# Feed-forward rows turned one chunk later with a bias behind the norm, and causal output rows added behind the first maximum

## What was changed

In F the turn of batch 1's normed rows moves behind one more chunk. The bias row of the experts becomes an item of its own; for batch 1 it stands behind the statistics (and so behind GpSimd's root) of D's first norm, and for batch 0 where it was. The turn of D's first normed rows also moves behind one more chunk. In the D stage `d_add` of the head before stands behind the first of the four maxima, ahead of the late items of `start`, where it stood behind the last maximum, ahead of the reciprocals.

```diff
 F_ITEMS = [
-    ("x_add", "X", 1), ("stats", "F", 1), ("chunk", 3), ("hat", "F", 1), ("chunk", 4), ("turnx", "F", 1),
-    ("chunk", 5), ("split", "F", 1), ("F_gate", 1), *chunks(6, 10), ("F_split", 1, 0), ("chunk", 10),
-    ("F_split", 1, 1), ("chunk", 11), ("F_out", 0), ("chunk", 12), ("stats", "D", 0), ("chunk", 13), ("hat", "D", 0),
-    ("chunk", 14), ("turnx", "D", 0), ("chunk", 15), ("split", "D", 0), ("chunk", 16), ("keys", "D", 0),
+    ("x_add", "X", 1), ("stats", "F", 1), ("chunk", 3), ("hat", "F", 1), ("chunk", 4), ("chunk", 5),
+    ("turnx", "F", 1), ("chunk", 6), ("split", "F", 1), ("F_gate", 1), *chunks(7, 10), ("F_split", 1, 0), ("chunk", 10),
+    ("F_split", 1, 1), ("chunk", 11), ("F_out", 0), ("chunk", 12), ("stats", "D", 0), ("F_bias", 1), ("chunk", 13),
+    ("hat", "D", 0), ("chunk", 14), ("chunk", 15), ("turnx", "D", 0), ("chunk", 16), ("split", "D", 0), ("keys", "D", 0),
...
@@ GpSimd, f_split @@
-                if k:
-                    pool.wait_ge(f_bias_s, 2 * b + 2)
-                    add_row(b, f_bias[:, b], "F")
+
+            def f_add_bias(b):
+                pool.wait_ge(f_bias_s, 2 * b + 2)
+                add_row(b, f_bias[:, b], "F")
...
@@ VectorE, heads 16 to 31 @@
                 if more:
                     max_scores(gh + 1, 0)
+                if gh % H:
+                    d_add(gh - 1)
                 follow(do, start)
...
                 if more:
                     max_scores(gh + 1, 3)
-                if gh % H:
-                    d_add(gh - 1)
-                if more:
                     reciprocals(gh + 1, 0)
                 follow(do, end)
```

More of the change, by code:

```diff
@@ L91 @@
     8: [("x_add", "X", 0)], 9: [("stats", "F", 0)], 10: [("hat", "F", 0)], 11: [("turnx", "F", 0)],
-    12: [("split", "F", 0), ("F_gate", 0)], 14: [("F_split", 0, 0)], 15: [("F_split", 0, 1)]}
+    12: [("split", "F", 0), ("F_gate", 0)], 14: [("F_split", 0, 0)], 15: [("F_split", 0, 1), ("F_bias", 0)]}
 X_FILL = [[("hidden", 0)], [("hidden", 1)], [("chunk", 0)], [("chunk", 1)], [("chunk", 2)]]
 F_ITEMS = [
-    ("x_add", "X", 1), ("stats", "F", 1), ("chunk", 3), ("hat", "F", 1), ("chunk", 4), ("turnx", "F", 1),
-    ("chunk", 5), ("split", "F", 1), ("F_gate", 1), *chunks(6, 10), ("F_split", 1, 0), ("chunk", 10),
-    ("F_split", 1, 1), ("chunk", 11), ("F_out", 0), ("chunk", 12), ("stats", "D", 0), ("chunk", 13), ("hat", "D", 0),
-    ("chunk", 14), ("turnx", "D", 0), ("chunk", 15), ("split", "D", 0), ("chunk", 16), ("keys", "D", 0),
+    ("x_add", "X", 1), ("stats", "F", 1), ("chunk", 3), ("hat", "F", 1), ("chunk", 4), ("chunk", 5),
+    ("turnx", "F", 1), ("chunk", 6), ("split", "F", 1), ("F_gate", 1), *chunks(7, 10), ("F_split", 1, 0), ("chunk", 10),
+    ("F_split", 1, 1), ("chunk", 11), ("F_out", 0), ("chunk", 12), ("stats", "D", 0), ("F_bias", 1), ("chunk", 13),
+    ("hat", "D", 0), ("chunk", 14), ("chunk", 15), ("turnx", "D", 0), ("chunk", 16), ("split", "D", 0), ("keys", "D", 0),
     ("chunk", 17), ("values", 0), ("queries", 16), ("chunk", 18), ("chunk", 19), ("queries", 17), ("chunk", 20), ("chunk", 21),
@@ L555, in x_bias @@
                 g.tensor_copy(causal_bf[:], const("causal", P)).then_inc(bf_ready, 1)
-            do = {"stats": norm, "F_main": f_main, "F_gate": f_gate, "F_split": f_split, "X_bias": x_bias,
+            do = {"stats": norm, "F_main": f_main, "F_gate": f_gate, "F_split": f_split, "F_bias": f_add_bias, "X_bias": x_bias,
                   "E_o": e_o_piece, "E_s": e_beta}
```

## The computation

```python
x = x + _L0_attn_ref(_layernorm(x), ...)            # A
x = x + _L0_xattn_ref(ctx_1024, _layernorm(x), ...) # X: 8 heads per batch
x = x + _L0_ffn_ref(_layernorm(x), ...)             # F
x = x + _L1_attn_ref(_layernorm(x), ...)            # D: 8 heads per batch, causal
x = x + _L1_xattn_ref(_layernorm(x), ctx_1024, ...) # E
x = x + _L1_ffn_ref(_layernorm(x), ...)             # M: 8 experts, top 2 by row

def _L0_ffn_ref(x, ...):                            # F, per batch
    main = gelu(x @ W1m + b1m) @ W2m + b2m
    top_vals, top_idx = lax.top_k(softmax(mean(x, axis=1) @ w_gate + b_gate), 2)
    eo = gelu(x @ W1e[top_idx] + b1e[top_idx]) @ W2e[top_idx] + b2e[top_idx]
    return a * main + (1.0 - a) * einsum('bk,bknd->bnd', gate_w, eo)

def _L1_attn_ref(x, ...):                           # D
    probs = softmax(where(causal, (q + pe) @ (k + pe).T * scale, min))
    return concat_heads(probs @ v) @ Wo
```

## Baseline

| quantity | before |
|---|---|
| time, median of 3 | 512.22 us (511.79 to 513.49) |
| profiled execution: time, span | 512.39 us, 510.6 us |
| TensorE busy | 487.3 us, 95% of the span |
| VectorE, ScalarE, GpSimd busy | 309.5, 282.0, 158.2 us |
| chain that ended last, by engine | PE 76%, DVE 12%, ACT 6%, issue 3%, POOL 2% |

### One profiled run, no edit

One profiled execution on the slowest core, in us unless ns is written; L12 is line 12 of the kernel. 1 busy time (PEld: TensorE's weight loads), 2 busy tenths in 40 slices (PEclk: granted clock), 3 DMA queues, 4 the chain that ended last, 5 costly groups with the idle time before them and its releaser, 6 DMA issues.

```text
span 510.6 us, 8998 instructions
## 1 busy us (share of the span) xinstructions
PE 487.3 (95%) x3156; PEld 416.5 (82%) x3156; DVE 309.5 (61%) x877; ACT 282.0 (55%) x599; POOL 158.2 (31%) x226
## 2 busy tenths in 40 slices
PE   3999999999999999998899999999999999999997
PEld 2787888889888888787787787777767788999996
DVE  5367878777688787733536767686788323652111
ACT  1346676765566766556346555556455347474442
POOL 4225333433533436511532534445351010100000
PEclk9999999999999999999999999999999999999999
DMA  8900000000000021002600000000000000000000
GB/s 217 311 25 1 1 2 1 1 2 1 0 1 2 2 61 33 0 2 75 185 1 1 21 22 23 0 22 22 21 1 2 1 1 1 1 0 22 1 1 22
DMA packets 17586, 14.18 MB, mean 28 GB/s; under 512 B 2915, under 2 KB 14469, under 8 KB 17541
## 3 DMA queue, kind: packets, MB, share of 16 engines
q1 hardware_dynamic: 17541, 13.60, 9.8%
HBM read 13.07 MB, written 0.52 MB: 27 GB/s over the span
## 4 chain that ended last, share of the span: by engine, by line
PE 76%; DVE 12%; ACT 6%; issue 3%; POOL 2%; DMA 1%; DVEq 0%; ACTq 0%; POOLq 0%
PE psum L1334 66%; PE psum L1520 6%; DVE pT_lo L1119 3%; PE psum L1566 3%; DVE neg_max L1096 2%; ACT pT_hi L774 2%; PE psum L1345 1%; DVE xhat L880 1%; ACT h_full L646 1%; DVE bn L869 1%; ACT probs L765 1%; DVE x L1064 1%; POOL rstd L448 1%; DMA x<-x_dram 1%; ACT L646 1%
## 5 line engine op out<-in xcount | busy, mean ns | idle before, releaser
L765 ACT ACTIVATE probs<-psum,neg_max 128x592 f32<-128x592 f32 (+4 forms) x128 | 82.2, 643 | 84.6 <-DVE neg_max L1096 84.4
L1096 DVE TENSOR_REDUCE neg_max<-psum 128x1 f32<-128x592 f32 (+4 forms) x128 | 80.0, 627 | 39.3 <-PE psum L1334 38.0
L492 POOL TENSOR_SCALAR probs<-probs,rdenom 128x589 f32<-128x589 f32 x64 | 49.0, 765 | 93.3 <-DVE rdenom L1113 93.3
L1334 PE MATMUL psum<-k_hi,q_hi 128*128 128x296 f32 (+1 forms) x192 | 70.5, 367 | 2.2 <-ACT probs L765 1.9
L1119 DVE TENSOR_TENSOR pT_lo<-psum,pT_hi 128x512 fp32r<-128x512 f32 (+1 forms) x80 | 53.1, 681 | 25.9 <-ACT pT_hi L774 25.6
L646 ACT ACTIVATE h_full<-psum,M_b 128x512 f32<-128x512 f32 x64 | 43.7, 688 | 45.3 <-PE psum L1334 44.6
L1334 PEld LDWEIGHTS psum<-M_w,h_full 128*128 128x128 f32 x512 | 62.1, 192 | 2.7
L1334 PE MATMUL psum<-M_w,h_full 128*128 128x128 f32 x512 | 62.3, 275 | 0.0
L1334 PE MATMUL psum<-k_hi,q_lo 128*128 128x296 f32 (+1 forms) x192 | 58.6, 305 | 0.0
L1334 PE MATMUL psum<-k_lo,q_hi 128*128 128x296 f32 (+1 forms) x192 | 58.6, 305 | 0.0
L1334 PE MATMUL psum<-z_hi,w_hi 128*128 128x512 f32 x120 | 55.9, 466 | 0.9 <-ACT h_full L646 0.8
(11 more groups left out here) (240 smaller groups left out, 930.5 us busy)
## 6 DMA issues: line engine op xcount, KB each, us to landing
M_w<-M_w_dram SPq DMA_DIRECT2D x8, 256.0 KB, 2.8
F_W1e<-F_W1e_dram SPq DMA_DIRECT2D x4, 256.0 KB, 2.8
F_W2e<-F_W2e_dram SPq DMA_DIRECT2D x4, 256.0 KB, 3.1
x<-x_dram SPq DMA_DIRECT2D x2, 256.0 KB, 3.1
X_WqT<-X_WqT_dram SPq DMA_DIRECT2D x1, 512.0 KB, 7.5
X_WkT<-X_WkvT_dram SPq DMA_DIRECT2D x1, 512.0 KB, 8.8
X_WvT<-X_WkvT_dram SPq DMA_DIRECT2D x1, 512.0 KB, 5.6
X_Wo<-X_Wo_dram SPq DMA_DIRECT2D x1, 512.0 KB, 6.8
```

Source lines behind the costliest of these rows:

```text
L492: g.tensor_scalar(probs[hd.p][:, i, 0:S + C], probs[hd.p][:, i, 0:S + C], rdenom[:, hd.p, i:i + 1], 1.0, ALU.mult, ALU.mult).then_inc(prob ...
L765: a.activation(dst, src, ACT.Exp, bias=neg_max[:, hd.p, i:i + 1], accum_out=sums[:, hd.p, i:i + 1]).then_inc(exp_done, 1)
L1096: v.tensor_reduce(neg_max[:, hd.p, i:i + 1], scores, axes, ALU.max, negate=True).then_inc(max_ready, 1)
L1334: return nc.tensor.matmul(out, lhsT, rhs, start=start, stop=stop, skip_group_check=True)
```

## On the chip

The kernel needs nearly the same time, 0.36% more.

| | before | after |
|---|---|---|
| time, median | 512.00 us | 513.76 us |
| ratio to before, 95% interval | | 1.0036 (1.0019 to 1.0053) |
| profiled execution: time, span | 512.39, 510.6 us | 513.66, 511.9 us |

The change made the kernel slower by 1.76 us (1.0 to 2.7 us by the interval); 2.8 us less was forecast. The span can be cut at three marks that both kernels have: the start of batch 1's first addition to x that opens the feed-forward (VectorE, `x<-psum,x`), the first projection of the D stage (TensorE, `psum<-D_Wo,uT`), and its last one.

What follows compares the result with a forecast made beforehand. The prediction took TensorE, busy 95% of the span, to bound the kernel, so only its removed waits count: 512.2 - 3.2 (feed-forward) + 0.2 = 509.2 us, with D net zero; range 507.9 to 510.5 us.

Steps and rivals of the forecast that it cites:

- the first turn: In F, at batch 1's normed rows: one more chunk ahead covers TensorE's wait of 1.47 us.
- D's first normed rows would be ready earlier: End of F: with GpSimd's 1.28 us bias behind the norm, rows come near 250.4 us, not 252.0; TensorE's 1.77 us wait goes.
- the forecast's 250.4 us: In F: when the second turn would be due and D's first normed rows would come, in place of 252.0 us.
- the sum: Whole kernel: 512.2 - 3.2 + 0.2 = 509.2 us, F giving 1.47 + 1.77 = 3.2 us, less at most some 0.2.
- the early addition nets to zero: D's late heads: up to 1 us lost at head 28, about as much gained at heads 27, 30 and 31.
- TensorE doesn't wait in an ordinary head: In D: the added rows fill a stretch where VectorE waits 3.46 us for TensorE, so nothing is gained there.

## Looking back

### Why the forecast was wrong

The forecast was 509.2 us: 3.2 us gained in the feed-forward, nothing in the attention stage D. Measured were 513.76 us. Cut into stages, the feed-forward became 1.38 us longer and D 1.44 us longer. There are two main causes, of about the same size: the two stops ahead of the norms' turns became one long stop that lowered TensorE's clock, and the early addition to x delayed VectorE's other work for the heads. Each loss was shown with the other taken away: with the feed-forward part alone that stage was 1.59 us longer and D as before; with the early addition alone D was 1.46 us longer and the feed-forward as before.

**Right: the first turn.** The chunk moved ahead of batch 1's turn does cover its wait of 1.47 us; the turn starts without a stop in the changed kernel.

**Wrong: that D's first normed rows would be ready earlier.** The forecast took GpSimd's 1.28 us for the bias off the path to these rows and expected the 1.77 us stop ahead of them to go. But their turn came 1.53 us later against the start of the feed-forward, 25.10 in place of 23.57 us (the forecast's 250.4 us would have been 21.9 us), which uses up the whole second chunk of 1.58 us. TensorE's stops ahead of the two turns were 1.47 + 1.77 = 3.24 us before and are one stop of 3.25 us after: the change joined them and removed nothing.

What the forecast left out is that GpSimd holds VectorE up when both run at once. TensorE, now ahead by the first gain, frees GpSimd's split of the second expert's weights earlier, so that it starts with the landing of the loads, together with VectorE's scaling of the same expert's other weights: 0.49 + 0.35 us of VectorE became 1.37 + 1.39 us, so that the statistics behind them came about 1.9 us later. And the bias row, moved behind the root, starts in the same moment as the normed rows that the root releases: 1.11 us became 2.05 us, so that of the 1.28 us that were moved off the path 0.94 us came back on it. The trace of the kernel before held the warning: the same two VectorE instructions of the first expert, beside GpSimd's split, took 1.30 and 1.38 us there.

With the bias held until the rows were written the feed-forward was 2.65 us shorter than in the changed kernel, with the split held until VectorE was done 2.71 us shorter, and with both, and the addition put back, the kernel took 509.47 us (ratio 0.9948, 0.9929 to 0.9966). That the loads of the expert weights alone set the rows is ruled out by this. Even then a stop of 1.43 us was left, and the feed-forward gained 1.86 us against before and not the 3.2 us forecast. What is left follows a chain that begins as the loads land: VectorE's scaling and sum (0.49 and 0.34 us), then GpSimd's split (1.05 and 1.28 us), then the root. No run took that chain apart.

The Trainium skill has this rule in "SBUF — State Buffer", section "SBUF: two separate sides": a pair of SBUF ports that VectorE and GpSimd share is an exclusive lock, held for a whole instruction; a VectorE instruction needs it in a mode that uses two ports, or with two inputs in SBUF against a GpSimd instruction that reads SBUF, and the one that comes second blocks fully. The trace agrees: VectorE's bias sum, with two inputs in SBUF, begun at 245.20 us, ends at 246.59 us, right behind GpSimd's instruction, which ends at 246.43 us, and GpSimd's own 1.04 and 1.36 us are close to the 1.04 and 1.27 us that it took with the split held until VectorE's two instructions were done. In that run the statistics and the addition that reads PSUM, each with one input in SBUF, ran beside the split and kept their times (0.87 and 0.68 us), as the rule's condition has it. Which mode the scaling and the normed rows ran in no trace here shows.

**Missing from the sum: what a stop leaves behind.** In the profiled executions two stops of 1.5 and 1.8 us left the clock at 2.4 GHz; the joined one of 3.25 us did not. TensorE ran at 1.2 GHz behind it, from 252.0 us on, and was back at 2.4 GHz by 256 us. With the stop cut to 2.02 us the clock stayed up, and of the 2.65 us that this gave only 1.23 us were the stop: from D's turn to D's first projection the same work took 25.32 us in place of 26.76 us. The slow clock cost 1.4 us, the whole of the stage's loss.

**Wrong: the early addition nets to zero.** The forecast saw that VectorE waits 3.46 us for TensorE in front of the second maximum of an ordinary late head, and counted a loss of up to 1 us for head 28 and as much gained at heads 27, 30 and 31. Head 28 did lose 0.90 us. Of the gain, head 31 gave 0.60 us and head 27 gave 0.16 us, but head 30 lost 0.37 us. Left out were the heads 17, 18, 20 and 21 (0.32, 0.20, 0.22 and 0.18 us), where steps of batch 1's norm stand in the same gap. In head 18 the gap had 1.01 us left beside the norm's rows, and the addition needs 1.13 us and about 0.26 us of waiting for the projection; what doesn't fit delays the second maximum and what VectorE does behind it. There it next takes up the queries of the head after next, which go through ScalarE to GpSimd, and TensorE's first scores of that head wait for GpSimd's low part of them (`q_lo`). With the early addition alone `q_lo` ended 0.36, 0.21, 0.25 and 0.17 us later in heads 17, 18, 20 and 21, against the projection ahead of it, close to what each head lost. In head 28 the loss goes through the exponentials.

The forecast's sentence that TensorE doesn't wait in an ordinary head held where VectorE's gap is wide: heads 19, 22 to 26 and 29 changed by at most 0.04 us. But the rows were no proof that TensorE had time to spare. In heads 17 to 21 its first scores start 0.14 to 0.17 us behind the end of `q_lo`, before the change as well as with the early addition, though the profile lists no wait there. This chain is read from the code and the times; no run moved `q_lo` alone.

The measured 1.76 us (1.0 to 2.7 us) are less than the 2.8 us of the two stages. The part ahead of the feed-forward, with the same instructions, differed by 1.5 us between the two profiled executions; how much of that is in the medians was not measured. Part of it lies in the median of before, which holds executions with a lower mean clock: against the 511.50 us of the others the loss would be about 2.3 us, an estimate.

### What to carry to other kernels

Before a norm is moved so that an engine's wait closes, look at what the other engines start in that moment: work of GpSimd that is moved off a chain can come back into it by holding up VectorE, and an instruction pulled forward by a gain can do the same. If the same two engines already meet elsewhere in the trace, their times there are the price. Count a stop that is shifted as joined to the next one, not as removed, until the chain that ends it is shown to be shorter; one long stop can cost more than two short ones, by the clock (1.4 us here). A gap in which an engine waits has room only for what is left beside the items that other heads put there, head by head. That the profile lists no wait for an engine does not show that it has time to spare; compare its start with the end of what it is tied to.

### What the runs showed of the hardware

- VectorE stretched by GpSimd: tensor_scalar on SBUF, 128x512, 0.49 to 1.37 us; scalar_tensor_tensor on SBUF, 128x128, 0.35 to 1.39 us; four tensor_scalar, 128x128 each, 1.11 to 2.05 us; GpSimd's instructions beside them took 1.04, 1.36 and 1.26 us, against 1.04, 1.27 and 1.28 us without them. In the run with the split held, the addition that reads PSUM and SBUF (0.68 us) and the statistics (0.87 us) kept their times while GpSimd's split ran.
- TensorE's clock, in the profiled executions: behind stops of 3.25 and 3.23 us it fell to 1.2 GHz, behind stops of 2.02, 1.94, 1.77, 1.47 and 1.43 us it stayed at 2.4 GHz.
- Ahead of the feed-forward the same instructions took 226.9 to 228.5 us from one execution to the next; from there on stages with the same code repeat to about 0.2 us.
